# Four GNN layers on one core: the sums of layers 2 and 3 read their moving operand in even-odd order

## What was changed

The moving operand is read with the parity of the node outermost: first the 64 even nodes, then the 64 odd ones, each 200 bytes after the one before. The sum stands in PSUM in that order, and DVE's instruction, the same one as before, reads PSUM with a view that puts the nodes back in their order. Layer 1's sums are not touched.

```diff
@@ -1230,7 +1230,7 @@
                             wait_source(hi)
                         h, at = half_of(hi)
                         mm = pe.matmul(ps_y[slot], source[:, hi, :],
-                                       adj_in[slot][h].rearrange("p (g c) -> p g c", c=HALF)[:, :, at:at + 2],
+                                       adj_in[slot][h].rearrange("p (g c) -> p c g", c=HALF)[:, at:at + 2, :],
                                        start=(hi == 0), stop=(hi == NB - 1))
                     return mm
 
@@ -1814,12 +1814,14 @@
 
                 def take_sums(c, n, b, s):
 
+                    sums = ps_y[s].rearrange("p (i g) -> p g i", i=2)
+                    y = yT[s].rearrange("p (g i) -> p g i", i=2)
                     dve.wait_ge(y_summed, n + 1 + SUMMED0)
                     if layer == L1:
-                        c.then(dve.tensor_copy(yT[s], ps_y[s]))
+                        c.then(dve.tensor_copy(y, sums))
                     else:
                         dve.wait_ge(hT_copied, n + 1 + DONE0)
-                        c.then(dve.tensor_tensor(yT[s], ps_y[s], hT[s], ALU.add))
+                        c.then(dve.tensor_tensor(y, sums, hT[s].rearrange("p (g i) -> p g i", i=2), ALU.add))
                     dve.sem_inc(yT_copied, 1)
```

## The program it belongs to

```python
edge_index = jnp.stack([src, dst])
h = jnp.maximum(_layernorm(x, axis=-1), 0.0)
x = x + _L0_gnn_ref(h, edge_index, edge_attr_16, ...)
h = jnp.maximum(_layernorm(x, axis=-1), 0.0)
x = x + _L1_gnn_ref(h, edge_index, ...)
h = jnp.maximum(_layernorm(x, axis=-1), 0.0)
x = x + _L2_gnn_ref(h, edge_index, edge_weight, ...)
h = jnp.maximum(_layernorm(x, axis=-1), 0.0)
x = x + _L3_gnn_ref(h, edge_index, edge_weight, ...)
```

```python
agg = jax.ops.segment_sum(x[src], dst, num_segments=n)       # layer 2
out = agg @ W_rel.T + b_rel + x @ W_root.T

msg = x[src] * ew[:, None]                                   # layer 3, two times
agg = jax.ops.segment_sum(msg, dst, num_segments=n)
agg = agg + x
```

## The kernel as it stood

| | before |
|---|---|
| median of 3 runs | 7296.18 us (7290.62 to 7305.98) |
| the profiled execution | 7296.55 us |
| its span | 7294.6 us |
| PE (TensorE matmul) busy | 5849.1 us, 80% |
| PEld (its weight loads) busy | 5029.9 us, 69% |
| DVE (VectorE) busy | 3776.2 us, 52% |
| ACT (ScalarE) busy | 2386.0 us, 33% |
| sums of layers 2 and 3 (L1232) in the chain that ended last | 24% |
| from 3500 to 4500 us, inside those sums: granted TensorE clock | 1.00 of full speed |
| in the same stretch: DMA share, and rate | 0.67, 262 to 263 GB/s |

### One profiled run, no edit

The page is one execution under the profiler, slowest core; times in us unless marked ns, Lnnn a source line. Parts: engine busy times, 40 slices in busy tenths (PEclk is TensorE's granted clock), DMA queues, the critical chain, the costliest instruction groups (busy, mean ns, idle before and its releaser), DMA issues.

```text
span 7294.6 us, 166287 instructions
## 1 busy us (share of the span) xinstructions
PE 5849.1 (80%) x48672; PEld 5029.9 (69%) x48673; DVE 3776.2 (52%) x8806; ACT 2386.0 (33%) x7158; POOL 1702.5 (23%) x1782
## 2 busy tenths in 40 slices
PE   1777779999999999689999999998166566666666
PEld 1666668787777778689999999998144444444444
DVE  7999988888888878521111111102144444444444
ACT  2666665555555555311000000002022222222222
POOL 1000000000000000100000000001777777777771
PEclk9999999999999999889999999998577777777776
DMA  6777778888888888736666666662222222222221
GB/s 191 296 293 293 297 292 326 327 326 326 327 323 322 329 321 326 238 152 262 269 258 264 267 260 264 266 259 106 46 60 61 60 60 60 61 61 60 60 60 30
DMA packets 416841, 1542.50 MB, mean 211 GB/s; under 512 B 73499, under 2 KB 104229, under 8 KB 364796
## 3 DMA queue, kind: packets, MB, share of 16 engines
q1 hardware_dynamic: 357428, 1408.48, 51.1%
q0 software_dynamic: 59008, 129.85, 7.5%
q10 hardware_dynamic: 130, 0.80, 0.1%
HBM read 797.39 MB, written 743.08 MB: 211 GB/s over the span
## 4 chain that ended last, share of the span: by engine, by line
PE 57%; POOL 13%; DVE 10%; issue 10%; ACT 3%; DMA 3%; ACTq 2%; SPq 0%; DVEq 0%; POOLq 0%
PE psum L1232 24%; PE psum L1187 15%; POOL field L871 13%; PE psum L1152 8%; DVE field L1702 5%; PE psum L1461 3%; PE psum L1439 3%; ACT field L993 2%; ACTq L979 1%; DVE field L1695 1%; ACT field L1100 1%; PE psum L1283 1%; PE psum L1178 1%; PE psum L1140 1%; DMA field<-head_table,cmp 1%
## 5 line engine op out<-in xcount | busy, mean ns | idle before, releaser
L1187 PE MATMUL psum<-field 128*128 128x200 bf16 (+1 forms) x14112 | 2069.5, 273 | 49.0 <-DVE field L1702 40.5
L993 ACT COPY field<-psum x4704 | 1667.7, 418 | 1132.7 <-PE psum L1187 1036.0
L1232 PE MATMUL psum<-field 128*128 128x128 f32 x14406 | 1773.3, 284 | 0.0
L1232 PEld LDWEIGHTS psum<-field 128*128 128x128 f32 x14406 | 1757.2, 190 | 0.0
L1702 DVE TENSOR_TENSOR field<-field 128x1176 bf16<-128x1176 bf16 x2352 | 1649.7, 762 | 0.0
L871 POOL DMA_INDIRECT field<-head_table,cmp x1563 | 1502.9, 962 | 476.3 <-issue 469.6
L1187 PEld LDWEIGHTS psum<-field 128*128 128x128 bf16 x14112 | 1056.9, 99 | 332.2 <-issue 51.3
L1178 PE MATMUL psum<-zero_b 128*128 128x2 bf16 x4704 | 795.3, 169 | 271.0 <-ACT field L993 189.8
L1100 ACT COPY field<-psum x1611 | 432.0, 268 | 1050.9 <-PE psum L1461 742.3
L1461 PE MATMUL psum<-field,params 128*128 x3222 | 733.6, 347 | 0.3
L1178 PEld LDWEIGHTS psum<-zero_b 128*128 128x128 bf16 x4704 | 466.9, 99 | 383.6 <-issue 345.6
(11 more groups left out here) (311 smaller groups left out, 3803.3 us busy)
## 6 DMA issues: line engine op xcount, KB each, us to landing
adj<-field SPq DMA_DIRECT2D x1764, 400.0 KB, 4.1
field<-adj SPq DMA_DIRECT2D x294, 1600.0 KB, 9.4
X<-adj SPq DMA_DIRECT2D x49, 1600.0 KB, 7.7
work<-adj SPq DMA_DIRECT2D x49, 1600.0 KB, 7.7
field<-head_table,cmp POOLq DMA_INDIRECT x1563
field<-in_edge_attr SPq DMA_DIRECT2D x4, 3072.0 KB, 23.7
head_table<-field SPq DMA_DIRECT2D x7, 476.0 KB, 3.2
tile_rows<-field SPq DMA_DIRECT2D x1, 3328.0 KB, 19.1
```

The source lines that it names most:

```text
L993: act.copy(evac[:, :, bass.ds(place, HALF)], build_banks[:, bass.ds(bank, NSEG * SEG)].rearrange("p (w c) -> p w c", w=ARRAYS)).then_inc(p ...
L1187: mm = pe.matmul(build_banks[:, bass.ds(cur[j % ROUND], end - first)], hot, pr[:, first:end], start=False, stop=True, skip_group_check=True)
L1232: mm = pe.matmul(ps_y[slot], source[:, hi, :], adj_in[slot][h].rearrange("p (g c) -> p g c", c=HALF)[:, :, at:at + 2], start=(hi == 0), st ...
```

## Expected

TensorE alone was taken to bound the sums of layers 2 and 3: 14406 instructions, each 0.10 to 0.114 us longer, add 1430 to 1640 us to 7296, giving 8730 to 8940. Predicted 8900 us, range 8300 to 9150.

## On the chip

Change in run time: +24.1%.

| | before | after |
|---|---|---|
| median | 7295.56 us (7283.88 to 7307.22, 8 runs) | 9057.05 us (9043.2 to 9063.49, 8 runs) |
| ratio to before | | 1.2411, 95% interval 1.2397 to 1.2424 |

What follows compares the result with a forecast made beforehand.

Steps and rivals of the forecast that it cites:

- TensorE sets the pace, and all of the growth reaches the end: Sums of layers 2 and 3: 14406 matmuls have no idle time ahead, so none of the 1430 to 1640 us is hidden.
- VectorE's restoring of the order costs nothing: VectorE's read and add, 0.291 us each, may lengthen, but half a block of matmuls behind every hand-over hides it.
- The price was read from another operand: Weights read as single floats 200 bytes apart cost twice contiguous, 0.22 or 0.235 us for 128; moving data assumed alike.
- the growth of one instruction: Each matmul instruction in the sums of layers 2 and 3 grows by 0.10 to 0.114 us.
- the sum's 8730 to 8940 us: Whole kernel: 14406 instructions' growth of 1430 to 1640 us, none hidden, gives this time.
- The spacing of 0.117 us: Four one-column matmuls with spaced weights take 0.61 us, less the last one's 0.256: 0.117 us apart, 0.235 for 128 floats.
- The strongest way to the other side: Moving read in layers 2 and 3: two runs of 64 save 158 us, giving 7140 us; chance of faster 0.13.
- the pairs' 0.011 us above contiguous floats: Moving read of 64 pairs: an instruction costs 0.121 us against 0.11 us with a contiguous float operand.

## Looking back

### Why the prediction was right

**Main cause.** The change takes 1761 us more, all of them in the 14406 float matmul instructions of the sums, because TensorE now finds only one moving float at a time in each aligned stretch of 16 bytes. Before, two neighbouring nodes were read one after the other out of one stretch: 0.121 us an instruction. After, they still lie in one stretch but are read 64 floats apart, and the instruction takes 0.243 us; 128 floats in 128 different stretches took no longer (0.2180 us at a step of 192 bytes, 0.2265 at 16 bytes). Three runs show it. With every second float of a contiguous stretch, so that two of them share 16 bytes, an instruction took 0.1135 us; with every fourth, one to 16 bytes, 0.2265 us and the kernel 8818 us; and with the pairs of before moved by one float, so that half of them lie across an edge of 16 bytes, 0.1753 us and the kernel 8077 us. The Trainium skill ("Advanced Engine Details and Errata", SBUF Cachelines) states lines of 16 bytes and asks for at least two hits on a line. The traces of these runs agree, for TensorE's moving operand, in where the step comes (0.1135 us at two hits, 0.2265 at one). For the pairs of before, which have two hits as well, the measured 0.1212 us is 8.5% above the 0.1117 of contiguous floats, and there the measurement decides.

**TensorE sets the pace, and all of the growth reaches the end: right.** The prediction said that no part would be hidden. 147 blocks grew by 11.97 us each, 1760 us, and the kernel by 1761. TensorE had no idle time ahead of these instructions in either trace.

**VectorE's restoring of the order costs nothing: right.** With VectorE's new views alone the kernel took 7295.73 us, a ratio of 0.9999 (0.9989 to 1.0009). The instruction lasts 292 ns, and lasted 291: reading PSUM by turns from its first and its second 64 floats did not even lengthen it.

**The price was read from another operand: the right size, a little low, and in part luck.** The kernel before already read single floats 200 bytes apart, as the weights of some 64-column matmuls in layer 1. The prediction took twice the contiguous price from their loads (0.22 us for 128 floats) and 0.235 us from the spacing of their matmuls, and assumed that moving data is read alike. The moving read came out at 0.243 us, near both. That the weights are slow for the same reason isn't shown: no run changed their spacing, and that 64 neighbouring weight columns would load faster was taken for granted. The trace of before has few rows on it. Two transposes with 64 neighbouring weight columns, at a granted clock of 0.50, stand 0.057 us apart (0.24 us, less the last one's 0.183), which speaks for it:

```profile
5259.70 0.24 PE L1416 MATMUL psum<-ident,work 4*64 4x4 f32 x2 [1.91 <-DVEq L2063]
```

Two ordinary matmuls with 74 neighbouring weight columns and one moving column, 55 us into the kernel, stand 0.12 us apart (0.38 us, less the last one's 0.26), as far as the 64 spaced columns do. The trace's readings of the clock begin only at 147 us, so these two decide nothing:

```profile
55.52 0.38 PE L1127 MATMUL psum<-field,tri 74*74 74x1 f32 x2 [55.52 <-DVEq L1571]
```

The term that was mis-sized is the growth of one instruction, 0.10 to 0.114 us in the forecast and 0.122 measured; over 14406 instructions this is the difference between the sum's 8730 to 8940 us and the measured 9057, which lies inside the range up to 9150. The spacing of 0.117 us came from four instructions and the length of the last one, and 0.005 us in it, doubled for 128 floats, is already about 140 us of the total. Part of the price is peculiar to the step of 200 bytes: single floats 16 bytes apart take 0.2265 us, 192 bytes apart 0.2180, and 200 bytes apart 0.2431. Why is open.

**The strongest way to the other side: its size held, its premise didn't.** It said that the pairs' 0.011 us above contiguous floats is the price of many short runs, and that two long runs of one step save it, for 7140 us. With really contiguous floats the kernel took 7158 us, so that saving of 0.0095 us an instruction exists. But it can't be had by longer runs of single floats: fewer and longer runs with a worse sharing of stretches cost 0.122 us more. The kernel before stood 137 us above the fastest read measured for this operand, and nothing that was measured would have let the change win more.

### What to carry to other kernels

Keep at least two floats of each aligned 16-byte stretch together in the order in which TensorE reads a moving operand of floats (0.1135 us for 128 floats with two to a stretch, 0.2265 with one), and look at where an operand begins as well as at its steps: one float of shift cost 775 us here. Before an access pattern is changed, look in the trace for any instruction that already reads that way, even on another operand or in another layer; its spacing in the timeline, not its length, gives an estimate of the price. Compare it with a like instruction that reads neighbouring data, or it isn't known what the spacing comes from. A VectorE instruction that waits for the sums anyway can restore an order for nothing, but that is no reason to spoil the order in which the busiest engine reads.

### What the runs showed that was not expected

- The two floats of a stretch need not be neighbours: every second float costs 0.1135 us for 128, contiguous ones 0.1117.
- The step matters a little beyond the stretches: 128 single floats take 0.2180 us at 192 bytes, 0.2265 at 16 bytes, 0.2431 at 200 bytes; and 64 pairs at 200 bytes take 0.1212, where 128 floats with as many stretches take 0.1135 at a step of 8 bytes. From 192 to 200 bytes it would be 14406 x 0.0251 = 362 us of this kernel.
- VectorE read 128 floats of PSUM, one of the first 64 and one of the second 64 by turns, in 292 ns, as fast as contiguous ones (291 ns).
- Two floats of one stretch that are read 64 floats apart save nothing: 0.2431 us for 128, where the same two read one after the other took 0.1212.
